# Expert lists padded from two queues, and the first expert family without a loop

**Profile.** One profiled execution on the slowest core, in us unless ns is written; L12 is line 12 of the kernel. 1 busy time (PEld: TensorE's weight loads), 2 busy tenths in 40 slices (PEclk: granted clock), 3 DMA queues, 4 the chain that ended last, 5 costly groups with the idle time before them and its releaser, 6 DMA issues. The chain is left out here.

```text
span 1956.9 us, 60973 instructions
## 1 busy us (share of the span) xinstructions
PE 1759.9 (90%) x17447; PEld 1424.0 (73%) x17448; DVE 1490.2 (76%) x5372; ACT 1348.5 (69%) x3191; POOL 1335.9 (68%) x1723
## 2 busy tenths in 40 slices
PE   1999999999999989998599999996299999999993
PEld 1577777777677669997366666664299889999993
DVE  4588888888888859998589999996277767766672
ACT  0488888888888855553498888884276667666661
POOL 2488888888888837778126666667455445788887
PEclk7599999999999979999699999997599999999997
DMA  2000000000000020000001132111322222455553
GB/s 68 14 16 13 13 13 13 13 13 14 14 14 13 5 88 1 0 0 0 11 17 46 46 98 79 46 46 58 87 77 74 69 67 75 75 74 74 75 71 32
DMA packets 84852, 79.45 MB, mean 41 GB/s; under 512 B 15722, under 2 KB 75314, under 8 KB 84370
## 3 DMA queue, kind: packets, MB, share of 16 engines
q0 software_dynamic: 33184, 35.95, 9.2%
q1 hardware_dynamic: 48828, 40.23, 7.2%
q10 hardware_dynamic: 2678, 1.49, 0.3%
HBM read 41.64 MB, written 42.40 MB: 43 GB/s over the span
## 5 line engine op out<-in xcount | busy, mean ns | idle before, releaser
L1462 POOL DMA_INDIRECT lists<-b_listed,b_slots x256 | 258.1, 1008 | 200.3 <-DVE b_slots L1340 130.7
L1630 POOL DMA_INDIRECT out_dram<-c_yw,c_ids x142 | 223.4, 1573 | 44.2 <-issue 36.3
L1628 POOL DMA_INDIRECT out_dram<-c_yw,c_ids x142 | 138.2, 973 | 150.2 <-DVE c_yw L1602 128.0
L1560 ACT ACTIVATE c_hT<-s_bank,b_all 128x256 f32<-128x256 f32 x284 | 120.2, 471 | 147.5 <-PE s_bank L1530 145.4
L832 POOL TENSOR_TENSOR qm<-qkT,qmask 128x256 f32<-128x256 f32 x256 | 161.1, 629 | 31.0 <-ACT qkT L720 31.0
L796 DVE TENSOR_TENSOR prob<-s_bank,bias_tab 128x1024 f32<-128x1024 f32 x128 | 155.4, 1214 | 0.8 <-PE s_bank L655 0.8
L686 PE MATMUL s_bank<-qm,km 64*128 64x256 f32 x1024 | 149.5, 412 | 0.0
L739 ACT ACTIVATE root<-s_bank 128x1024 bf16<-128x1024 f32 x128 | 131.2, 1025 | 23.0 <-PE s_bank L686 16.2
L626 PE MATMUL bank<-vx,prob 128*64 128x18 f32 x4096 | 144.9, 214 | 0.0
L626 PEld LDWEIGHTS bank<-vx,prob 128*64 128x64 f32 x4096 | 132.1, 140 | 16.4 <-issue 1.7
L816 POOL TENSOR_SCALAR o_hat<-o_p,mv,rstd 128x128 f32<-128x128 f32 x128 | 101.7, 795 | 55.9 <-ACT rstd L711 55.8
(11 more groups left out here) (259 smaller groups left out, 5287.4 us busy)
## 6 DMA issues: line engine op xcount, KB each, us to landing
c_rowsin<-lists SPq DMA_DIRECT2D x142, 132.0 KB
out_dram<-c_yw,c_ids POOLq DMA_INDIRECT x284
lists<-b_listed,b_slots POOLq DMA_INDIRECT x256, 2.3
x_in<-in_x_dram SPq DMA_DIRECT2D x48, 64.0 KB
x_in<-in_x_dram SPq DMA_DIRECT2D x48, 48.0 KB
lists<-in_c_pads_dram SPq DMA_DIRECT2D x2, 1056.0 KB, 7.2
lists<-in_c_pads_dram SPq DMA_DIRECT2D x16, 132.0 KB, 2.5
out_dram<-in_c_pads_dram SPq DMA_DIRECT2D x1, 2048.0 KB, 15.3
```

The costliest lines, as they stand in the source:

```text
L1462: pool.indirect_dma_start(lists, bass.IndirectOffsetOnAxis(ap=slots[t.slot(4)][:, 2 * j + k:2 * j + k + 1], axis=0), listed[t.slot(4)][:, ...
L1560: nc.scalar.activation(hT[a][:, f, :], b_h[f], ACT.Gelu, bias=b1_all[:, bass.ds(e * FB + f, 1)]).then_inc(s["h_ready"], 1)
L1628: pool.indirect_dma_start(out, target, yw[t.slot(YW)][:, j, :], None).then_inc(added[t.slot(4)], 16)
L1630: pool.indirect_dma_start(out, target, yw[t.slot(YW)][:, j, :], None, compute_op=ALU.add).then_inc(added[t.slot(4)], 16)
```

**Old kernel.**

| | before |
|---|---|
| median of three runs | 1951.62 us (1950.95 to 1953.09) |
| profiled execution, its own time | 1959.61 us |
| profiled execution, span | 1956.9 us |
| mean granted TensorE clock | 0.944 |
| PE busy | 1759.9 us (90%) |
| VectorE busy | 1490.2 us (76%) |
| ScalarE busy | 1348.5 us (69%) |
| GpSimd busy | 1335.9 us (68%) |
| first row load of the expert stage | at 1401.79 us |
| last first-family product of VectorE (L1602) | starts at 1679.0 us |

**Task.**

```python
# layer 1: windowed attention and a feed-forward, layer 2: decayed mixing and a feed-forward, then
xt = layernorm(t).reshape(16384, 128)
gate = softmax(xt @ Wg)                       # 8 experts
topv, topi = top_k(gate, 2)
topv = topv / (sum(topv) + 1e-6)
for e in range(8):
    h = gelu(xt @ W1[e] + b1[e])              # 128 -> 512
    ye = h @ W2[e] + b2[e]                    # 512 -> 128
    out = out + ye * scores[:, e:e + 1]       # only where e is one of the token's two
t = t + out
```

**Patch.** The padding of the second family's eight lists moves from SyncE's queue to ScalarE's, and both are written out instead of looped. In the expert stage the steps 0 to 72 are written out in every engine's program; the second family's loop stays.

```diff
@@ run_families
-    for s in range(depth):
-        step(known(s))
-    done = steady(depth, FAM_UNITS)
-    for s in range(done, FAM_UNITS + reach):
+    for s in range(FAM_UNITS + reach):
         step(known(s))
     done = steady(FAM_UNITS + reach, UNITS)
@@ routing stage
+            def pad_lists(eng, family):
+
+                for e in range(EXPERTS):
+                    of = EXPERTS * family + e
+                    first = eng.value_load(pad_row[0:1, of:of + 1], min_val=0, max_val=2 * FAMILY - PADS)
+                    eng.dma_start(lists[bass.ds(first, PADS), :], c_pads[PADS * e:PADS * e + PADS, :]).then_inc(pads, 16)
...
                     sp.wait_ge(r_step, 1)
-                    for family in range(2):
-                        with sp.Fori(0, EXPERTS) as e:
-                            first = sp.value_load(pad_row[0:1, bass.ds(e + EXPERTS * family, 1)], min_val=0, max_val=2 * FAMILY - PADS)
-                            sp.dma_start(lists[bass.ds(first, PADS), :], c_pads[bass.ds(e * PADS, PADS), :]).then_inc(pads, 16)
+                    pad_lists(sp, 0)
                     sp.wait_ge(pads, 16 * LISTS)
...
                     run_all(CHUNKS, DEPTH, step)
+
+                    act.wait_ge(r_step, 1)
+                    pad_lists(act, 1)
```

**Predicted.** The prediction took TensorE to bound the first family and GpSimd the second. From 1951.6 us it took 11.5 us for the first family and nothing for the padding, giving 1940 us, range 1935 to 1947.

**After the run.** New time over old: 0.9948, so faster.

The kernel after takes 1943.52 us in the median of nine runs (1939.45 to 1950.22), the one before 1953.48 us in nine runs (1950.95 to 1960.25). The ratio is 0.9948 with a 95% interval of 0.9929 to 0.9966, so 10.2 us are gained, between 6.6 and 13.9.

What follows compares the result with a forecast made beforehand.

Steps and rivals of the forecast that it cites:

- The padding: End of the routing stage: two queues issue it in about half the time; counted for nothing, one microsecond at most.
- a difference between stretches: First family: TensorE idles 0.34 us in 40 written out, 11.3 us in three looped windows of 60 us each.
- the count by work: First family: VectorE's records give 3.53 us a unit written out against 3.83 looped; over 47 units 14 us saved.
- the count by idle time: First family: TensorE's 11.3 us of idleness in the loop falls to 1.5 us in 180, so 9.7 us saved.
- the term: First family written out instead of looped: 11.5 us saved, taken between 9.7 and 14 us.
- One for one to the end: Second family, bound by GpSimd, begins when the first is done, so an earlier end there moves the finish equally.
- The rival: First family written out: six code-fetch stalls of 4.4 us replace the loop's 9.7 us, giving 1968 us; slower had chance 0.03.

**Why the prediction was right, and where it was off.**

The forecast was 1940 us in a range of 1935 to 1947, with a chance of 0.86 for faster; measured were 1943.5 us, a ratio of 0.9948 (0.9929 to 0.9966). The first family, below, is the units of rows for each token's first expert; its loop is the 48 steps that ran as three rounds of 16.

**The main cause.** VectorE's looped program of the first family held TensorE up, and writing it out ended that. With VectorE alone written out and everything else as before, the kernel's ratio to the one before was 0.9957 (0.9939 to 0.9976), and the time from the first row load to the last first-family product fell from 277.2 to 265.1 us; the whole change brings it to 263.9. With every engine but VectorE written out it stayed at 277.3 us, ratio 1.0017. With one round of 48 steps in VectorE's loop, and so without a return, it was 264.6 us. The forecast said that the loop's idle time on TensorE would go, which held. It said neither whose loop it was nor why TensorE stood: it took the gain from a difference between stretches, and the change wrote out every engine's loop, so it came out right without knowing the cause. The loop is VectorE's, although TensorE is the engine that is busy, 169 of the 180 us over the loop.

**The parts of the 12.1 us,** worked out from the traces and not each parted by a run. At each of the two returns to the loop's head VectorE stood 2.65 and 2.84 us, and TensorE lost 3.23 and 3.42 us by it: 6.6 us. Behind the second return TensorE's granted clock was 0.95 and 0.90 in two windows of 12 us, where it stays at 1.00 with VectorE written out: (0.05 + 0.10) x 12 = 1.8 us. Between the returns TensorE idled 3.91 us of 132 with the loop and 1.16 with VectorE written out: 2.1% of some 176 us for 48 steps, 3.7 us. In all 12.1. The last part is put down to the loop's work in registers, which is argued, not shown: the program as a whole executes 60,973 instructions with the loop and 60,804 with VectorE's 48 steps written out, 3.5 fewer a step, or 22.5 against 19.0 of VectorE's own.

**The padding** was forecast at nothing, because GpSimd's last scatter ends the stage anyway. With the padding alone the ratio was 0.9997 (0.9976 to 1.0018), and in the full change the padding was issued in 9.8 us instead of 26.8 (about half had been forecast), while the gap from the last scatter to the first row load went from 8.83 to 8.97 us.

**The size** was put at 11.5 us, between 9.7 (by TensorE's idle time) and 14 (by VectorE's finished work). The first family's own saving in the traces is 13.3 us, near the count by work; the count by idle time leaves out at least the lower clock, 1.8 us. The runs give 10.2 us (6.6 to 13.9). So the term was undersized in the traces and somewhat oversized in the runs, within what their interval allows; I can't say which.

**One for one to the end** held to 1 us: 13.3 us saved in the first family, 12.3 at the end of the kernel. GpSimd sets the pace of the second family: its adding writes ran from 1683.5 to 1948.3 us before and from 1663.8 to 1929.5 after, 264.8 and 265.7 us. TensorE is as busy there, 59.6 to 59.8 us of 60, but it is ahead, and it can lose time without a loss to the whole (below).

**The rival,** stalls of the written-out program's own in fetching code, forecast at 1968 us with six stalls of 4.4 us, did not come: over the written-out steps VectorE's longest wait on issue is 0.3 us, and TensorE idles 1.4 us in 180. Code is fetched there too, seven packets of the instruction queue q14 and four of q8 in 62 us, and nothing stands for it. The 4.4 us were an assumption that no run here shows; where a loop's return did stall, VectorE stood 2.6 to 3.7 us.

**What the change moved.** VectorE's second-family loop, clean before (three waits of 0.2 us), now stands 8.6 us in all at its three returns, 3.1 at most. Waits of VectorE in the kernel after from 1640 us on, and a window of 12 us around the first of these returns beside the next one:

```profile
DVE c_ids L1582 <- issue: 8.6, 3, 3.1
```

```profile
1710.00:1722.00 12.00, 8.85 (x77) 8.60 (x76) 6.58 (x18) 5.16 (x12) 10.08 (x7) 1.00 0.48 67
1722.00:1734.00 12.00, 11.96 (x104) 11.73 (x103) 7.88 (x24) 7.89 (x19) 9.96 (x7) 1.00 0.54 69
```

TensorE (first busy figure) loses 3 us there, GpSimd (the last one, 10.08 and 9.96) goes on at its pace. The stalls use up slack and hardly any time: VectorE's last product starts 23.9 us ahead of the last adding write before and 14.7 us ahead after, while the writes take 0.9 us longer in all.

**What to carry to other kernels.**

Where the busiest engine shows short holes at a fixed distance, look at which engine stands on "issue" at a loop's head, and write out that engine's loop alone: here one engine of five gave 12.1 of 13.3 us. A return to a loop's head is paid only where the engine that returns is waited for: with VectorE written out, ScalarE still stood up to 3.3 us at its two returns and TensorE idled 1.5 us in 180; and VectorE's stalls in the second family, which GpSimd binds, cost 0.9 us at most. Shortening a task that ends before the one that the barrier waits for (17 us off the padding) is worth nothing.

**What the runs showed of the hardware that was not expected.**

An engine's return to a loop's head can take 2.6 to 3.7 us, or almost nothing, with the same body. In the kernel before ScalarE's second-family loop stood about 3 us at each of three returns; with the padding's 50 instructions ahead of it in ScalarE's program, and all else of that loop the same, it stood 0.7 us at most. The DMA queues of that kernel from 1720 to 1900 us, three rounds of the second family in which neither ScalarE nor VectorE stands, hold no packet of queue q14:

```profile
q0 software_dynamic: 13709, 6.25, 38.6%
q1 hardware_dynamic: 7344, 6.90, 14.7%
q8 instruction: 1, 0.02, 0.0%
```

In the kernel before, from 1528.5 to 1590.4 us, about one round of the first family in which both stand, there are ten:

```profile
q14 instruction: 10, 0.08, 0.4%
```

So in these two stretches the loops that stand at their return fetch code in every round, and the ones that don't fetch none from that queue. The Trainium skill, "Runtime: NRT & Kernel Launch", section "Instruction fetch mechanics", says that a taken branch whose target isn't in the window of code that the engine holds forces a fetch before execution goes on. The traces agree, with 2.65 us of VectorE standing at its first return and two packets of code in that time. The same section of the Trainium skill gives the fetched blocks as 16 KiB. Here queue q14 moved 0.88 MB in 107 packets over the whole kernel before, 8.2 KB each, and only q8 moved 16.4 KB each (0.90 MB in 55). The packets of q14 come singly: in the kernel after, around the first return of VectorE's second-family loop, five of them begin at 1714.4, 1716.0, 1718.4, 1724.1 and 1746.6 us. So for the queue that serves these returns the measurement decides.

Which loops are clean stays open. Moving VectorE's loops by 204 and by 216 instructions gave first-family stalls of 3.7 and 2.6 us and left the second-family loop clean. In every kernel here that has returns of VectorE, its first loop in the stage stands and a second one, where there is one, is clean, so either the place or being first can be the reason. ScalarE doesn't follow the order: in the kernel before both its loops stand, and in the kernel after its only loop in the stage stands nowhere.

A hole of some 3 us can also take the clock of TensorE with it, and need not. In the kernel before, TensorE stood 3.23 us at the first return and the clock stayed full; it stood 3.42 us at the second, to 1595.97 us, and from 1596.89 to 1600.30 us the granted clock was 0.50, the lower of its two levels (1.2 and 2.4 GHz). In 12 us windows it fell to 0.90 there and to 0.81 in the kernel with the padding alone, whose first family took 2.2 us longer though its stalls were no longer.
